# The operands of a border between two matmul stages are exchanged as four quarters instead of seven forms, and the weight ring has twelve places instead of nine

## The edit

- A border carries four quarters (B11, B12, B21, B22) instead of seven forms, in `spill_d`, `ctxt_d` and `stg`; `stg` shrinks from 14 to 8 blocks. VectorE forms T3, T1, T2 and T4 in place in `ta` out of the loaded quarters, each in one instruction over 14 or 16 blocks (6 in `w1` to `w2`), and one of two blocks for the last two outputs, which ScalarE now writes directly into `ta`. The per-output forms on VectorE and the copies from `stg` are gone.
- The quarters are loaded from ScalarE's queue (`load_b`), each when the last product that reads its slot is done; where `proj` follows the stage, they are loaded while `proj` runs. The slots change their roles from stage to stage (`ROLE`). In the first output of a stage m5 stands ahead of m6.
- `normlast` and the forms of the normalized context are gone; its results are stored from four buffers instead of two. The jobs hang on other hooks: the eight `trig` jobs stand ahead of the LayerNorm jobs of the first `fw` stage, which come eight hooks later.
- The weight ring has 12 places instead of 9, and the scratch memory for DMA descriptors is 8192 bytes. The ring of the loads and stores of `w3` and `w2` has 4 places instead of 7, and loads run 3 instead of 4 ahead.
- At the start x is loaded ahead of the constants, the weights wait for the second part of x, and the cast of x moves from VectorE to ScalarE.

```diff
...
-SLOT_ORDER = (0, 1, 3, 6, 5, 2, 4)
-PROD_OF = {0: "m1", 1: "m6", 2: "m4", 3: "m5", 4: "m3", 5: "m2", 6: "m7"}
+
+
+ROLE = {}
+for _s in SEVEN:
+    if SRC[_s[0]] == "fw":
+        ROLE[_s] = {"B11": 0, "T2": 1, "T4": 2, "T1": 3, "B22": 4, "B21": 5, "T3": 6}
+    else:
+        _w = ROLE[SEVEN[SEVEN.index(_s) - 1]]
+        ROLE[_s] = {"B11": _w["B11"], "B22": _w["T2"], "T1": _w["T1"], "T3": _w["T3"], "B21": _w["B21"],
+                    "T2": _w["T4"], "T4": _w["B22"]}
+STG_AT = {"B11": 0, "B12": 1, "B21": 2, "B22": 3}
 
...
-LT_N, LS_N = {}, {}
-_lt = _ls = 0
+LT_N, VT_N = {}, {}
+_lt = _vt = 0
 for _s in SEVEN:
     if SRC[_s[0]] != "fw":
         _lt += 1
-    if SRC[_s[0]] == "spill":
-        _ls += 1
-    LT_N[_s], LS_N[_s] = _lt, _ls
+        _vt += 2 if SRC[_s[0]] == "spill" else 1
+    LT_N[_s], VT_N[_s] = _lt, _vt
+
+
+def late(s):
+
+    return right_after(s) is not None and right_after(s)[0] == "proj"
+
...
-NRING = 7
+NRING = 4
...
-RING = 9
+RING = 12
...
-JOBS[_h[6]] += [("la", 4)]
+for b in range(8):
+    JOBS[_h[6 + b]] += [("trig", b)]
+JOBS[_h[14]] += [("la", 4)]
 for k in range(4, 12):
-    JOBS[_h[7 + 2 * (k - 4)]] += [("lb", k)]
-    JOBS[_h[8 + 2 * (k - 4)]] += [("lc", k)] + ([("la", k + 1)] if k < 11 else [])
-for b in range(8):
-    JOBS[_h[23 + b]] += [("trig", b)]
+    JOBS[_h[15 + 2 * (k - 4)]] += [("lb", k)]
...
-JOBS[_h[31]] += [("carry", 0)]
-_h = hooks_of(("h2", 0)) + hooks_of(("w3", 0)) + hooks_of(("fw", 1), 2) + hooks_of(("h1", 1))
-_h += hooks_of(("h2", 1)) + hooks_of(("w3", 1)) + hooks_of(("w1", 0)) + hooks_of(("w2", 0))
+JOBS[HOOK[("h2", 0), 0, 0]] += [("carry", 0)]
+_h = hooks_of(("h2", 0))[:-2] + hooks_of(("w3", 0))
+_h += [h for i, h in enumerate(hooks_of(("fw", 1))) if i % 4 != 3] + hooks_of(("h1", 1))[:-2]
+_h += hooks_of(("h2", 1))[:-2] + hooks_of(("w3", 1))[:-2] + hooks_of(("w1", 0))[:-2]
...
-    nc = bass.Bass("TRN2", target_bir_lowering=False)
+    nc = bass.Bass("TRN2", target_bir_lowering=False, dynamic_dma_scratch_size=8192)
...
-    ctxt_d = dram("ctxt_d", [2, 7 * 128 * 16 * C], BF16, "Internal")
-    spill_d = dram("spill_d", [2, 7 * 128 * 16 * C], BF16, "Internal")
+    ctxt_d = dram("ctxt_d", [2, 4 * 128 * 16 * C], BF16, "Internal")
+    spill_d = dram("spill_d", [2, 4 * 128 * 16 * C], BF16, "Internal")
...
-    STG = sbt("stg", [128, 14 * C], BF16)
+    STG = sbt("stg", [128, 8 * C], BF16)
...
-        copied = sum(1 for z in before if z[0] in T_KIND)
-        if copied:
-            for i in range(7):
-                engine.wait_ge(ld_s[i], 16 * copied)
...
-        sync.dma_start(out=x_ap(0), in_=ap(x_fm, 0, [[2048, 128], [1, 2048]])).then_inc(ld_x[0], 16)
+        for k in range(4):
+            sync.dma_start(out=x_ap(k), in_=ap(x_fm, k * 128 * 2048, [[2048, 128], [1, 2048]])).then_inc(ld_x[k], 16)
         sync.dma_start(out=cst[:, 0:NVEC], in_=vec_d.ap()).then_inc(ld_c, 16)
...
         def store_norm(t, j):
-            sync.wait_ge(v_nt, 16 * t + j + 1)
-            sync.dma_start(out=seven_dram(ctxt_d, t, j, 1),
-                           in_=ap(ATTB, 2 * n_t(j, 0), [[ATTBP, 128], [C, 7], [1, C]])).then_inc(st_n[j % 2], 16)
+            sync.dma_start(out=four_dram(ctxt_d, t, j),
+                           in_=ap(ATTB, 2 * n_t(j, 0), [[ATTBP, 128], [C, 4], [1, C]])).then_inc(st_n[j % 4], 16)
...
-                    if j:
-                        store_norm(t, j - 1)
                     sync.wait_ge(a_nrm, 16 * t + j + 1)
+                    store_norm(t, j)
...
-        def slot_load(s, i):
-
-            nxt = next_seven(s)
-            sync.wait_ge(p_m[PROD_OF[i]], U0[s] + N_OUT[s[0]])
-            if SRC[nxt[0]] == "ctx":
-                sync.dma_start(out=ta(i, 0, 16), in_=slot_dram(ctxt_d, nxt[1], i, 16)).then_inc(ld_t[i], 16)
-            else:
-                n = N_OUT[s[0]] - 2
-                sync.dma_start(out=ta(i, 0, n), in_=slot_dram(spill_d, spill_half(s), i, n)).then_inc(ld_t[i], 16)
-
-        def slot_copy(s, i):
-
-            n = N_OUT[s[0]]
-            sync.dma_start(out=ta(i, n - 2), in_=stg((U0[s] + n - 2) % 2, i)).then_inc(ld_s[i], 16)
-
         def spill(s, o):
             u = U0[s] + o
-            sync.wait_ge(v_tf, TU[u] + 1)
-            sync.dma_start(out=seven_dram(spill_d, spill_half(s), o, 1),
-                           in_=ap(STG, (u % 2) * 7 * C, [[STGP, 128], [C, 7], [1, C]])).then_inc(st_tf[u % 2], 16)
+            for ev in (ev_c11, ev_c12, ev_c21, ev_c22):
+                sync.wait_ge(ev, TU[u] + 1)
+            sync.dma_start(out=four_dram(spill_d, spill_half(s), o),
+                           in_=ap(STG, (u % 2) * 4 * C, [[STGP, 128], [C, 4], [1, C]])).then_inc(st_tf[u % 2], 16)
 
         def seven_t(s):
-            n = N_OUT[s[0]]
-            for o in range(n - 1):
+            for o in range(N_OUT[s[0]]):
                 hook(s, o, 0)
-                if o:
+                if 1 <= o <= N_OUT[s[0]] - 2:
                     spill(s, o - 1)
                 hook(s, o, 1)
-            sync.wait_ge(st_tf[0], 16 * TF_END[s][0])
-            sync.wait_ge(st_tf[1], 16 * TF_END[s][1])
-            slot_load(s, 0)
-            slot_load(s, 1)
-            slot_load(s, 3)
-            hook(s, n - 1, 0)
-            slot_load(s, 6)
-            slot_load(s, 5)
-            hook(s, n - 1, 1)
-            sync.wait_ge(v_tf, TU[U0[s] + n - 2] + 1)
-            for i in (0, 1, 3, 6, 5):
-                slot_copy(s, i)
-            for i in (2, 4):
...
             o = n - 1
-            reload = next_seven(s) is not None and SRC[next_seven(s)[0]] == "ctx"
-            if reload and next_seven(s)[1] == 1:
-                for par in range(2):
-                    sync.wait_ge(st_n[par], 16 * 16)
             r_store(o - 1, "c22")
             r_store(o - 1, "c21")
-            if reload:
-                slot_load(s, 0)
-                slot_load(s, 1)
-                slot_load(s, 3)
             hook(s, o, 0)
-            if reload:
-                slot_load(s, 6)
             r_store(o, "c22")
...
+        gpsimd.wait_ge(ld_x[1], 16)
...
-            def operand(i, k):
+            def operand(role, k):
 
                 if src == "fw":
                     if k == 0:
@@ -996,26 +968,29 @@
                         tensor.wait_ge(v_fwt, 16 * t + 16)
                     return
                 if k == 0:
-                    tensor.wait_ge(ld_t[i], 16 * LT_N[s])
-                if src == "spill":
-                    ul = U0[before] + N_OUT[before[0]]
-                    if k == nk - 2:
-                        tensor.wait_ge(ld_s[i], 16 * LS_N[s])
-                    elif k == nk - 1:
-                        if i == 0:
-                            tensor.wait_ge(ev_c11, TU[ul - 1] + 1)
-                        elif i == 5:
-                            tensor.wait_ge(ev_c21, TU[ul - 1] + 1)
-                        elif i == 4:
-                            tensor.wait_ge(ev_c22, TU[ul - 1] + 1)
-                        else:
-                            tensor.wait_ge(v_tf, TU[ul - 1] + 1)
-
-            def product(name_m, u, bank, item, i, start):
+                    if role in ld_b:
+                        tensor.wait_ge(ld_b[role], 16 * LT_N[s])
+                    elif src == "ctx" or late(before):
+                        tensor.wait_ge(v_t[role], VT_N[s])
+                    else:
+                        tensor.wait_ge(v_t[role], VT_N[s] - 1)
+                if src == "spill" and k >= nk - 2:
+                    ul = U0[before] + N_OUT[before[0]] - 1
+                    if role == "B11":
+                        tensor.wait_ge(ev_c11, TU[ul] + k - nk + 2)
+                    elif role == "B21":
+                        tensor.wait_ge(ev_c21, TU[ul] + k - nk + 2)
+                    elif role == "B22":
+                        tensor.wait_ge(ev_c22, TU[ul] + k - nk + 2)
+                    elif k == nk - 2:
+                        tensor.wait_ge(v_t[role], VT_N[s])
+
+            def product(name_m, u, bank, item, role, start):
+                slot = ROLE[s][role]
                 for k in range(nk):
                     if u == U0[s]:
-                        operand(i, k)
-                    ins = tensor.matmul(psum[bank][:, 0:C], ring_w(item, k), ta(i, k),
+                        operand(role, k)
+                    ins = tensor.matmul(psum[bank][:, 0:C], ring_w(item, k), ta(slot, k),
...
-                m6(u)
                 if o:
+                    m6(u)
                     m4(u - 1)
-                m5(u)
+                    m5(u)
+                else:
+                    m5(u)
+                    m6(u)
...
+            if k == 4:
+                scalar.wait_ge(a_trig, 8)
+            x = ap(ATT, x_buf(k) * 2048, [[ATTP, 128], [1, 2048]])
+            scalar.activation(out=xb_all(k), in_=x, func=AF.Copy)
+            scalar.activation(out=sq_all(k), in_=x, func=AF.Square).then_inc(a_sqx, 1)
...
+        def load_b(s, quarter):
+
+            nxt = next_seven(s)
```

(210 more changed lines are left out.)

144 lines of the change are left out of this document (57 added, 87 removed).

## The program it belongs to

```python
def _L0_attn_ref(x, ...):                       # x is the normalized input, 1024 wide
    magnitude = jax.nn.sigmoid(einsum('bsd,ed->bse', x, W_mag) + b_mag) * 5.0
    phi = random_phases[None, None, :] * position * 0.01
    mem_r = jnp.cumsum(magnitude * x * cos(phi), axis=1)
    mem_i = jnp.cumsum(magnitude * x * sin(phi), axis=1)
    inv_sqrt = 1.0 / jnp.sqrt(jnp.cumsum(magnitude, axis=1) + 1e-08)
    phi_q = phi + einsum('bsd,ed->bse', x, W_q) + b_q
    ...                                          # retrieved_r, retrieved_i from mem, cos/sin(phi_q)
    context = jnp.concatenate([x * cos(phi), x * sin(phi), retrieved_r, retrieved_i], axis=-1)
    h = layernorm(context) * ln_g + ln_b         # 4096 wide
    h = jax.nn.gelu(einsum('bsf,gf->bsg', h, W1) + b1, approximate=False)   # 2048 wide
    return x + einsum('bsg,dg->bsd', h, W2) + b2

def _L0_ffn_ref(x, ...):
    h = jax.nn.silu(_tlin(x, w1_w, w1_s)) * _tlin(x, w2_w, w2_s)            # 4096 wide
    h = jax.nn.gelu(_tlin(h, h1_w, h1_s), approximate=False)
    h = jax.nn.gelu(_tlin(h, h2_w, h2_s), approximate=False)
    return _tlin(h, w3_w, w3_s)

xn = _layernorm(x)
x = x + _L0_attn_ref(xn, ...) + _L0_ffn_ref(xn, ...)
```

## Baseline

| what | before |
|---|---|
| device time, median of 3 runs | 3328.65 us (3322.84 to 3328.77) |
| the profiled execution's own time | 3305.22 us |
| span of the profiled core (core 4) | 3303.0 us |
| spans of the 8 cores | 3281.1 to 3303.0 us |
| PE busy | 2949.3 us (89%) |
| DVE busy | 1847.9 us (56%) |
| ACT busy | 889.3 us (27%) |
| DMA moved | 599.49 MB, mean 182 GB/s |
| granted TensorE clock, profiled core | 0.953 |

### Its profile

One profiled execution on the slowest core, in us unless ns is written; L12 is line 12 of the kernel. 1 busy time (PEld: TensorE's weight loads), 2 busy tenths in 40 slices (PEclk: granted clock), 3 DMA queues, 4 the chain that ended last, 5 costly groups with the idle time before them and its releaser, 6 DMA issues.

```text
span 3303.0 us, 41163 instructions; the slowest of 8 cores (3281.1 to 3303.0 us)
## 1 busy us (share of the span) xinstructions
PE 2949.3 (89%) x13236; PEld 1334.7 (40%) x13504; DVE 1847.9 (56%) x2947; ACT 889.3 (27%) x1209; POOL 267.0 (8%) x496
## 2 busy tenths in 40 slices
PE   7998999996899995899999899799999676995998
PEld 3443444442344442344444344344444322442443
DVE  7562466771567762475466577567775444443345
ACT  2443321112243332223233333333342112210110
POOL 0001000010000000010000000000000000000000
PEclk9998999997999997999999999899999887998999
DMA  8775788888777778795599877977777998979768
GB/s 183 169 165 140 149 186 184 170 175 241 164 157 161 155 148 261 175 208 100 110 183 217 180 157 158 226 176 156 156 161 175 267 258 242 187 181 265 162 130 223
DMA packets 287746, 599.49 MB, mean 182 GB/s; under 512 B 18992, under 2 KB 172464, under 8 KB 280112
## 3 DMA queue, kind: packets, MB, share of 16 engines
q0 software_dynamic: 70848, 249.59, 45.9%
q1 hardware_dynamic: 216688, 347.25, 33.6%
HBM read 668.34 MB, written 162.00 MB: 251 GB/s over the span
## 4 chain that ended last, share of the span: by engine, by line
PE 65%; DMA 18%; DVE 6%; issue 5%; SPq 3%; ACT 2%; another core or an unknown queue 0%; DVEq 0%; ACTq 0%; POOL 0%; POOLq 0%
PE ps L1018 49%; PE ps L956 11%; DMA ctxt_d<-att 6%; PE ps L980 3%; DMA ta<-stg 3%; DMA wr<-h_t 3%; SPq L712 2%; DMA q_d<-sc 2%; DMA ta<-ctxt_d 1%; DMA wr<-w_t 1%; ACT att L1195 1%; DVE wr L1637 1%; DMA res_d<-att 1%; DVE att L1419 1%; SPq L707 0%
## 5 line engine op out<-in xcount | busy, mean ns | idle before, releaser
L1018 PE MATMUL ps<-ta,wr 128*128 128x512 bf16 x10097 | 2269.4, 384 | 230.6 <-DMA ta<-ctxt_d 74.1
L1018 PEld LDWEIGHTS ps<-ta,wr 128*128 128x128 bf16 x10304 | 1015.5, 99 | 1478.7 <-issue 302.6
L956 PE MATMUL ps<-wr 128*128 128x512 bf16 x2005 | 442.5, 380 | 5.5 <-DVE stg L1675 2.1
L956 PEld LDWEIGHTS ps<-wr 128*128 128x128 bf16 x2048 | 200.7, 98 | 244.7 <-issue 6.3
L856 POOL DMA_DIRECT2D wr<-h_t x256 | 137.4, 537 | 1506.9 <-PE ps L1018 977.1
L1256 ACT ACTIVATE stg<-ps,cst 128x512 bf16<-128x512 f32 x180 | 123.2, 687 | 496.1 <-DVE ps L1692 203.0
L980 PE MATMUL ps<-wr 128*128 128x512 bf16 x753 | 179.1, 400 | 81.4 <-DMA wr<-wmag_t 41.0
L1637 DVE TENSOR_TENSOR wr<-wr 128x2048 bf16<-128x2048 bf16 (+1 forms) x96 | 112.9, 1176 | 191.1 <-PE ps L980 73.5
L1659 DVE TENSOR_TENSOR sc<-ps,sc 128x512 f32<-128x512 f32 x96 | 66.1, 689 | 238.3 <-PE ps L1018 126.3
L1602 DVE SCALAR_TENSOR_TENSOR ta<-ps,cst,sc 128x512 bf16<-128x512 f32 x128 | 93.4, 748 | 161.2 <-PE ps L956 97.7
L1700 DVE TENSOR_TENSOR ps<-ps,sc 128x512 f32<-128x512 f32 x96 | 67.0, 698 | 188.6 <-PE ps L1018 188.2
(11 more groups left out here) (156 smaller groups left out, 1933.9 us busy)
## 6 DMA issues: line engine op xcount, KB each, us to landing
wr<-h_t POOLq DMA_DIRECT2D x256, 512.0 KB, 7.6
spill_d<-stg SPq DMA_DIRECT2D x68, 896.0 KB, 5.5
ta<-spill_d SPq DMA_DIRECT2D x28, 1792.0 KB, 22.4
wr<-w_t POOLq DMA_DIRECT2D x96, 512.0 KB, 9.0
wr<-fw_t POOLq DMA_DIRECT2D x64, 512.0 KB, 6.4
ctxt_d<-att SPq DMA_DIRECT2D x32, 896.0 KB, 14.0
ta<-ctxt_d SPq DMA_DIRECT2D x14, 2048.0 KB, 32.5
ctx_d<-att SPq DMA_DIRECT2D x32, 512.0 KB, 6.4
```

The source lines that it names most:

```text
L956: ins = tensor.matmul(psum[2 * q + which][:, 0:C], ring_w(item, 8 * which + k), xn_mov(s, k, half), start=(k == 0), stop=(k == 7))
L1018: ins = tensor.matmul(psum[bank][:, 0:C], ring_w(item, k), ta(i, k), start=(start and k == 0), stop=(k == nk - 1), skip_group_check=not start)
```

## Expected

The prediction took TensorE to bound the kernel, busy 2949.3 of 3303.0 us, so only its idle time could be won. Its terms summed to minus 123 us, of which it kept about 107: 3222 us, range 3160 to 3285.

## Timing with the edit

The kernel now needs 4.3% less time.

| what | before | after |
|---|---|---|
| device time, median of 4 runs | 3325.74 us (3317.02 to 3328.77) | 3183.56 us |
| ratio, with its 95% interval | | 0.9568 (0.9524 to 0.9612) |
| span of the slowest core, profiled | 3303.0 us | 3173.6 us |
| spans of the 8 cores | 3281.1 to 3303.0 us | 3153.8 to 3173.6 us |
| PE busy, slowest core (matmuls in the record) | 2949.3 us (89%, 13236) | 2946.9 us (93%, 13504) |

A forecast was written before the change was run, and what follows sets the result against it.

The forecast's parts named there:

- The deeper ring: TensorE's waits for wmag, 41.0 us, were to shrink by 16 us with more places for weights.
- The wait for `stg` at proj: At the two borders into proj, TensorE's 39.4 us of waiting until `stg` is free was to shrink by 34 us.
- The last copies of the second half: Two waits on copies, 53.5 us, were to turn into waits for in-place sums, taking off 25 us.
- The waits for the context: TensorE's waits for the context's forms, 74.1 us, were to about halve with four loads instead of seven: minus 38 us.
- The waits behind VectorE's eviction: TensorE's waits behind VectorE at L1666, 48.2 us, were to shrink by 13 with fewer forms and four store buffers.
- The start: At the kernel's beginning, an earlier start was put at minus 5 us, a guess without a row.
- The LayerNorm jobs just ahead of sig: Jobs now ending just ahead of the sig stage were to cost 8 us, a guess without a row.
- The other side: Big sums stall VectorE in order and TensorE waits at six borders: plus 113 us, near 3385; slower given 0.09.

## Looking back

### Why the prediction was right in total, and which of its steps missed

The prediction was 3222 us with a range from 3160 to 3285; measured were 3183.56 us, 142 us less than before where it kept 107. The direction held. So did the view that the gain is idle time of TensorE, mostly: on the six cores with whole records 115 us of 137 are idle time, and 22 us are busy time, which the prediction had excluded by saying that the change can win only in idle time. Several of its terms missed, in both directions, so that the total is nearer than the steps are; that is in part luck.

**The main cause is the traffic.** The exchange of four quarters moves 515.27 MB instead of 599.49. The kernel before, with every instruction, copy and wait kept and only the bytes of its stores and loads cut to about four sevenths (520.59 MB; the rest of the operands is left out), took 0.9513 (0.9467 to 0.9560) of the time before; the change took 0.9568 (0.9524 to 0.9612). So fewer bytes alone gave about 162 us, as much as the whole change within the intervals. At the borders of before the DMA engines were busy without a gap (share 1.01 to 1.02 at 280 to 304 GB/s), a weight took 21.77 us for a median of 7.6, and VectorE and then TensorE stood behind it.

**It was not the place of the copies in their queue.** The prediction read the wait for `stg` at the entries of proj, 39.4 us, and the waits on the copies from `stg` into `ta`, 53.5 us, as the price of copies at the end of the exchange. With the copies sent on another engine's queue the kernel before took 0.9967 of its time, 11 us less, and they landed after 22.5 us, no sooner than the 21.1 of before. With place and queue kept and the bytes of the other transfers cut, they landed after 13.5 us. They were late because the DMA engines were full.

**The deeper ring** was to take 16 us off the 41.0 us of TensorE's waits for wmag, the weights of the sig and proj stages. These waits fell to 16.0 us, but most of that is not the ring's: with the ring of the changed kernel put back from twelve places to nine they were only 21.2 to 23.5 us, and with the bytes alone cut 15.9. In the time, going back to nine places cost some 19 us (0.9625 against 0.9568, intervals that overlap a little), and eleven places in the kernel before gave 27 us (0.9919). So the size was near and the place was not: part of the gain is the two sig stages, which are together 8.0 us shorter and back at the old length with nine places.

**The wait for `stg` at proj** was to shrink by 34 of 39.4 us. It shrank to 23.6, by 16. This step failed. The loads of the quarters were moved under proj, where proj's own stores of g from `stg` go out; such a store landed after 2.8 us in the median before and 9.6 after, and the chain of waits after the change has a slow one at each of the two proj stages:

```profile
753.86 30.82 DMA g_d<-stg
...
1241.64 29.31 DMA g_d<-stg
```

That the loads slow these stores is argued; no run took the loads away from proj.

**The last copies of the second half** were to go from 53.5 us to about 28, as waits for in-place sums. TensorE's idle stretches at those two borders after the change are 9.53, 1.29, 2.40 and 3.41 us at the first, and 6.92 and 2.16 us at the second, 25.7 in all, of which 19.9 are waits for sums. This step held, and the sum of 14 blocks was well sized: the chain of waits shows 3.90 us where 4.1 was forecast. But with the bytes alone cut, the copies themselves cost only 31.8 us there, so that most of this term too is traffic.

**The waits for the context** were to halve, from 74.1 to about 36, with four loads instead of seven. This step failed. At the borders from w3 to w1 and from w2 to w1 TensorE now waits 33.7 us (27.4 and 0.7 for evictions, 5.6 for sums) and 44.5 us (11.6, 16.0 and 0.4 for evictions and weights, and 16.5 for sums), 78 together. TensorE's waits after the change in the stretch from 2550 to 2650 us, and in that from 2860 to 2945 us:

```profile
PE ps L993 <- DVE sc L1733: 27.4, 2, 26.4
PE ps L993 <- DVE ta L1638: 5.6, 2, 5.0
```

```profile
PE ps L993 <- DVE ta L1638: 16.5, 1, 16.5
PE ps L993 <- DVE sc L1726: 16.0, 2, 15.5
PE ps L993 <- DVE sc L1733: 11.6, 2, 7.2
```

Four loads of 2 MB still fill the DMA engines (share 1.01 at 298 GB/s from 2564 to 2609 us), a small store of 256 KB between them takes 45.47 us, and VectorE stops for the residual behind it (48.6 us on `stg` from `res_d`). The prediction had left this ring of residuals out. Yet its four places are not what makes the stall from w3 to w1. With nine weight places and the same four residual places TensorE no longer waited long for evictions (12.2 us for 42.8), but for the sums (97.7 us for 42.6), and w3 and w1 together took 347.3 us for 341.9. Seven residual places on top of that changed this pair by 1.1 us and shortened w2 with the w1 behind it by 8.6 us; the time fell by 14 us (0.9582 against 0.9625). So at the first of these borders the rings change the name of the wait, and hardly the time; why TensorE waits no less at these two borders with four loads and the sums behind them than with seven loads is not shown.

**The waits behind VectorE's eviction**, 48.2 us, were to shrink by 13. This term was too small. After the change 42.8 us are left under that name, but 39.0 of them are the new stalls at the two borders into w1 just told, and elsewhere 3.8 us are left. With the bytes alone cut they were 19.8 us in all. Between the border stalls the stores of seven forms, the context's stores (14.0 us to landing before, 7.9 after) and the weights had also competed: the second h1 became 18.0 us shorter and the second w3 with the first w1 53.0, and with the bytes alone cut they were 17.2 and 49.6 us shorter. The second h1 now runs without a wait of TensorE, but for 4.9 us at its start.

**The start** gave 3.7 us for a guess of 5. **The LayerNorm jobs just ahead of sig** were to cost 8 us; sig became 8.0 us shorter instead, and kept its old length with nine ring places, so a cost of the later jobs is not seen. **The denser jobs in the second fw stage** were not in the sum: that stage became 16.0 us longer. In the kernel before, nearly the same step took 37 us there and gave 10.3 us back in w3 and w1 together, while the time as a whole stayed within its interval (1.0029, 0.9992 to 1.0067); so it did not carry the 53.0 us of that pair.

**The other side**, 3385 us from sums that stall TensorE in order, did not come: sums of 16 blocks take up to 4.43 us each, near the 4.7 forecast, and TensorE waited 42.6 us for sums in all.

The parts do not add up. Bytes alone gave 162 us and the ring 19 to 27, together 39 to 47 more than the 142 measured; by the lengths of the stages in the profiled executions, where bytes alone gave 122 us, the ring 13 to 16 and the change 126, the excess is only 9 to 12 (both are estimates, as if the two add). So something was lost again, and its size is uncertain. Against the run with the bytes alone two places are longer with the change: the second fw stage by 14.4 us, where the jobs stand denser, and w2 with the w1 behind it by 20.4 us, of which the few residual places make some 9. The four store buffers of the context, the order of m5 and m6 and the place of the loads were not tried alone.

### What to carry to other kernels

Where a border stalls, look at the DMA share of that window before looking at which transfer ended last. At a share of 1.0 the name of the last transfer says little: another queue for the copies changed the name of the wait and gave 11 us here, a ring deeper or less deep moved a stall from one stage to the next, and fewer bytes gave 162 us. It pays to send the operands from which the rest can be formed, if the forming engine has the time: here sums of 0.7 to 4.4 us each, for 14% of all bytes (599.49 to 515.27 MB). Small stores between large loads can take many times their usual time (45.47 us for a median of 6.2 here), and three more places for them gave 14 us. And before a stage is called shorter, look on which side of its border the stall is counted.

### What the runs showed of the hardware

- A copy of 128 KB within SBUF took as long on a queue that carried nothing else (22.5 us) as behind the large loads on their queue (21.1 us), while the large loads were under way. With the loads and stores cut to four sevenths of their bytes it took 13.5 us.
- A copy of 1792 KB from DRAM to DRAM on ScalarE's queue landed after 51.5 us in the median, where a load of the same size into SBUF on the same queue in the same run took 32.2.
- The granted clock in the windows around the stalls of before was 0.67 to 0.76 (a mix of the two levels, 2.4 GHz and 1.2 GHz), against 1.00, the upper level, from 500 to 700 us; TensorE was busy for 5.93 of 32.00 us in the first of them. Over the span it rose with the busy share, from 0.953 to 0.969.
- Right behind a stall of 10.23 us, 16 matmuls took 5.89 us (0.37 us each) at a granted clock of 0.61; from 2900 to 2940 us, at 1.00, TensorE made 186 weight loads, one for each matmul, in 40.00 us (0.215 us each). So a stall costs more than its idle time, and the fewer stalls after the change go with TensorE's busy time being 22 us shorter (columns: window, its length, busy us and instructions of PE, PEld, DVE, ACT and POOL, granted clock, DMA share, GB/s):

```profile
2703.20:2709.10 5.90, 5.89 (x16) 2.00 (x16) 0.00 (x0) 0.00 (x0) 0.00 (x0) 0.61 1.01 277
2900.00:2940.00 40.00, 39.79 (x183) 18.14 (x186) 13.75 (x19) 3.96 (x6) 3.19 (x6) 1.00 0.75 173
```
